# The last eight tiles in another order: channel halves of the spectrum, ranks from the logits, gated rows by tiles

**Trace summary.** One profiled execution on the slowest core, in us unless ns is written; L12 is line 12 of the kernel. 1 busy time (PEld: TensorE's weight loads), 2 busy tenths in 40 slices (PEclk: granted clock), 3 DMA queues, 4 the chain that ended last, 5 costly groups with the idle time before them and its releaser, 6 DMA issues.

```text
span 1249.4 us, 21119 instructions
## 1 busy us (share of the span) xinstructions
PE 1226.5 (98%) x8163; PEld 1200.4 (96%) x8163; DVE 861.1 (69%) x2557; ACT 587.9 (47%) x1110; POOL 404.2 (32%) x463
## 2 busy tenths in 40 slices
PE   5999999999999999999999999999999999999997
PEld 5999999999999999999999999999999999999986
DVE  6467676677666677666677666677666677666676
ACT  5644454444454444454444444444444444444432
POOL 4622332322332322332322332322332322332310
PEclk9999999999999999999999999999999999999999
DMA  7111111011111011111011111011111011110001
GB/s 244 39 39 52 51 48 42 16 49 52 51 44 46 14 51 51 52 42 48 14 52 51 52 39 51 14 52 51 52 39 51 14 52 51 52 39 16 14 13 34
DMA packets 23470, 57.26 MB, mean 46 GB/s; under 512 B 2825, under 2 KB 18506, under 8 KB 19402
## 3 DMA queue, kind: packets, MB, share of 16 engines
q1 hardware_dynamic: 22554, 55.13, 12.7%
q10 hardware_dynamic: 816, 0.79, 0.2%
HBM read 43.07 MB, written 12.85 MB: 45 GB/s over the span
## 4 chain that ended last, share of the span: by engine, by line
PE 95%; DVE 3%; ACT 1%; POOL 0%; DMA 0%; issue 0%; DVEq 0%; POOLq 0%
PE rotating L1237 17%; PE rotating L1239 17%; PE rotating L1238 17%; PE rows_ps L1237 10%; PE rows_ps L1238 10%; PE rows_ps L1239 10%; PE turn L1480 5%; PE turn L1464 2%; PE turn L1276 2%; PE rows_ps L1285 2%; PE turn L1237 1%; PE turn L1238 1%; PE turn L1239 1%; PE rotating L1345 1%; POOL w_l L434 0%; DMA prod<-dram_tok_w 0%
## 5 line engine op out<-in xcount | busy, mean ns | idle before, releaser
L575 ACT ACTIVATE gelu<-rotating,biases 128x392 f32<-128x392 f32 x256 | 149.1, 583 | 203.6 <-PE rotating L1239 203.5
L468 POOL TENSOR_TENSOR folded<-modulated 128x196 f32<-128x196 f32 x63 | 38.1, 604 | 558.0 <-DVE modulated L979 558.0
L455 POOL TENSOR_TENSOR gelu_l<-gelu,gelu_h 128x784 fp32r<-128x784 f32 x62 | 117.4, 1894 | 223.4 <-DVE norm L962 197.4
L440 POOL TENSOR_TENSOR patches_l<-patches,patches_h 128x384 fp32r<-128x384 f32 x186 | 184.8, 1023 | 0.3 <-ACT patches_h L533 0.3
L1237 PE MATMUL rotating<-gelu_h,w_h 128*128 128x392 f32 x512 | 177.7, 347 | 0.0
L1237 PE MATMUL rotating<-x_h,w_h 128*128 128x392 f32 x512 | 177.2, 346 | 0.0
L1239 PE MATMUL rotating<-x_h,w_l 128*128 128x392 f32 x512 | 174.7, 341 | 0.0
L1238 PE MATMUL rotating<-x_l,w_h 128*128 128x392 f32 x512 | 174.6, 341 | 0.0
L1238 PE MATMUL rotating<-gelu_l,w_h 128*128 128x392 f32 x512 | 174.3, 340 | 0.0
L1239 PE MATMUL rotating<-gelu_h,w_l 128*128 128x392 f32 x512 | 174.0, 340 | 0.0
L1237 PE MATMUL rows_ps<-tokw_h,patches_h 128*128 128x256 f32 x576 | 165.3, 287 | 7.6 <-POOL patches_l L446 7.6
(11 more groups left out here) (259 smaller groups left out, 2922.8 us busy)
## 6 DMA issues: line engine op xcount, KB each, us to landing
patches<-dram_x_rest SPq DMA_DIRECT2D x31, 1152.0 KB, 5.1
out<-h_sb SPq DMA_DIRECT2D x30, 384.0 KB, 2.9
patches<-dram_x_first SPq DMA_DIRECT2D x3, 384.0 KB, 5.1
h_sb<-dram_x_second SPq DMA_DIRECT2D x1, 768.0 KB, 8.4
prod<-dram_tok_w ACTq DMA_DIRECT2D x2, 256.0 KB, 5.6
gelu<-dram_w SPq DMA_DIRECT2D x1, 512.0 KB, 6.7
out<-h_sb SPq DMA_DIRECT2D x1, 512.0 KB, 2.9
out<-h_sb SPq DMA_DIRECT2D x2, 256.0 KB, 2.2
```

What stands on the lines that cost most here:

```text
L440: pool.tensor_tensor(patches_l[:, k, :], patches[:, k, :], patches_h[:, k, :].bitcast(F32), ALU.subtract).then_inc(pool_patches_lo, 1)
L455: pool.tensor_tensor(gelu_l[:, 2 * j:2 * j + 2, :], gelu[:, 2 * j:2 * j + 2, :], gelu_h[:, 2 * j:2 * j + 2, :].bitcast(F32), ALU.subtract)\
L468: pool.tensor_tensor(folded[:, m, 0, :, 1:NF], fwd, back, ALU.add)
L575: act.activation(gelu[:, k, :], bank(g + 1, UP[k])[:, 0:GT], ACT.Gelu, bias=b1_bias[:, k:k + 1]).then_inc(act_gelu, 1)
```

**Timings so far.**

| | us |
|---|---|
| median of 3 runs | 1251.4 (1250.5 to 1251.81) |
| the profiled execution | 1251.14 |
| its span in the trace | 1249.4 |
| PE busy in the span | 1226.5 (98%) |
| DVE busy in the span | 861.1 (69%) |
| from the end of the last MLP product (1212.5) to the end of the span | 36.9 |

**Task.**

```python
h = patches(x) @ W
# mixer, on n = layernorm(h)
x_proj = n @ in_w + in_b
mod = gelu(n @ mod_w1 + mod_b1) @ mod_w2 + mod_b2          # 256 -> 1024 -> 256
y = irfft(rfft(x_proj * mod, axis=tokens) * rfft(kernel))   # 196 tokens
h = h + y @ out_w + out_b
# feed-forward, on n = layernorm(h)
base = n @ base_W.T + base_b ;  shared = (n @ shared_A.T) @ shared_B.T
gate = softmax(n @ router_W.T + router_b)                   # 6 experts
sparse = top-2 of gate, divided by (their sum + 1e-6)
routed = sum_e sparse_e * ((n @ routed_A[e].T) @ routed_B[e].T)   # rank 16
h = h + base + shared + routed
```

**Modification.**

- The first quad's mixer product is put ahead of all of the last MLP product instead of behind its first two blocks; its statistics are interleaved with its additions, and the modulation and fold of the last half no longer stand inside the layer norm's chain but behind it.
- The spectrum of the last pair is done by channel halves. VectorE does the products of both halves and the sums of half 1, GpSimd the sums of half 0. The inverse DFT, the sine copy, y and the output product follow by halves, in other PSUM banks. ScalarE's exponential stands between the two sine copies.
- The transposes of the first quad's normalised tiles stand ahead of the DFT; three `keep_clock` groups of 5, 1 and 1 matmuls became one of 1, and the two groups of 2 in the second quad are gone.
- The ranks of the experts are taken from the logits, ahead of the exponential's result. The softmax is no longer divided out: the weight is exp / (sum of the two + 1e-6 * sum of all). The chain of 11 links behind the exponential becomes 3 for the ranks and 5 behind it.
- The last multiplication of the gate is done for each tile by one instruction with the tile's scale as a scalar; the transposes start by tile, the copies by pairs.
- In the second quad the normalised tiles are split evenly between VectorE and ScalarE (2 and 2 instead of 3 and 1), and so are the copies of the transposed tiles. The first quad's results are added behind VectorE's copy.

```diff
 # VectorE
-            layer_norm_scales(GROUPS + 1, stats, slice(0, 2), 2, meanwhile=lambda: (modulate(last, 1), last_fold()))
+            layer_norm_scales(GROUPS + 1, stats, slice(0, 2), 2)
+            modulate(last, 1)
+            last_fold()
             quad_normalise(0, (0, 1))
             last_fold_lo()
-            last_products()
-            spectrum_of_y(last)
+            half_products(0)
+            half_products(1)
             quad_logits(0)
-            whole_y(last)
+            whole_y_half(0)
+            quad_ranks(0)
+            whole_y_half(1)
             last_y_lo()
-            quad_gate(0)
+            quad_weights_of(0)
             quad_mixer(1, 1, 0)
             quad_stats(1, 1, 0)
+            quad_gated_rows(0)
             quad_mixer(1, 0, 1)
             stats = quad_stats(1, 0, 1)
             layer_norm_scales(GROUPS + 2, stats, slice(0, 2), 2)
-            quad_normalise(1, (0, 1, 2))
-            quad_finish(0)
+            quad_normalise(1, (0, 1))
+            last_quad_tokens_out()
+            quad_finish(0, 0)
+            quad_finish(0, 1)
             quad_logits(1)
-            quad_gate(1)
-            quad_gated_out()
-            quad_finish(1)
+            quad_ranks(1)
+            quad_weights_of(1)
+            quad_gated_rows(1)
+            last_quad_gated_out()
+            quad_finish(1, 0)
+            quad_finish(1, 1)
...
+            def half_products(m):
+                y_re, y_im, p_re, p_im = (channels(a, x, m) for a in (spec_y, prod) for x in range(2))
+                k_re, k_im = (channels(spec_k, x, m) for x in range(2))
+                x_re, x_im = (channels(turn, x, m) for x in range(2))
+                dve.wait_ge(pe_dft, GROUPS)
+                dve.tensor_tensor(y_re, x_re, k_re, ALU.mult)
+                dve.tensor_tensor(p_im, x_re, k_im, ALU.mult)
+                dve.wait_ge(pe_dft, GROUPS + 1)
+                dve.tensor_tensor(p_re, x_im, k_im, ALU.mult)
+                dve.tensor_tensor(y_im, x_im, k_re, ALU.mult).then_inc(dve_half_spec, 1)
+                if m == 1:
+                    dve.wait_ge(dve_half_spec, 2)
+                    dve.tensor_tensor(y_re, y_re, p_re, ALU.subtract)
+                    dve.tensor_tensor(y_im, y_im, p_im, ALU.add).then_inc(dve_half_spec, 1)
...
+            def quad_ranks(q):
+                logits = room.wide[:, 0]
...
+                quad_link(q, 4, dve.tensor_tensor(room.cmp[:, 0], other, own, ALU.subtract))
+                quad_link(q, 5, dve.tensor_tensor(flat(1), flat(0), room.thr, ALU.is_gt))
+                quad_link(q, 6, dve.tensor_reduce(room.wide[:, 3], room.cmp[:, 1], AX_X, ALU.add))
+            def quad_weights_of(q):
...
+                quad_link(q, 7, dve.scalar_tensor_tensor(out=wide(4), in0=wide(3), scalar=1.5, in1=wide(1),
+                                                         op0=ALU.is_lt, op1=ALU.mult), wait=False)
+                quad_link(q, 8, dve.tensor_reduce(small(1), room.wide[:, 1], AX_X, ALU.add))
+                quad_link(q, 9, dve.tensor_reduce(small(3), room.wide[:, 4], AX_X, ALU.add))
+                quad_link(q, 10, dve.scalar_tensor_tensor(out=small(4), in0=small(1), scalar=GATE_EPS, in1=small(3),
+                                                          op0=ALU.mult, op1=ALU.add))
+                quad_link(q, 11, dve.reciprocal(small(5), small(4)))
+            def quad_gated_rows(q):
+                for t in range(QUAD):
...
+                    dve.scalar_tensor_tensor(out=room.gated[:, t, :].rearrange("p (e r) -> p e r", r=RANK),
+                                             in0=hidden, scalar=room.small[:, 5, t:t + 1], in1=chosen, op0=ALU.mult,
+                                             op1=ALU.mult).then_inc(dve_tile_gated, 1)
 # GpSimd
+            def half_spectrum():
+                pool.wait_ge(quad_ones_row, 1)
+                pool.wait_ge(dve_half_spec, 1)
+                for x, op in ((0, ALU.subtract), (1, ALU.add)):
+                    pool.tensor_tensor(channels(spec_y, x, 0), channels(spec_y, x, 0), channels(prod, x, 0), op)\
+                        .then_inc(pool_half_spec, 1)
 # ScalarE
+            quad_normalise(0, (2, 3))
             last_fold_hi()
-            quad_normalise(0, (2, 3))
-            quad_tokens_out(0)
+            first_quad_tokens_out()
+            act.wait_ge(pe_idft, DH * last + 1)
+            y_sine_half(0)
             quad_exp(0)
-            y_sine(last)
+            act.wait_ge(pe_idft, DH * last + 2)
+            y_sine_half(1)
             last_y_hi()
             first_quad_gated_out()
-            quad_normalise(1, (3,))
-            quad_tokens_out(1)
+            quad_normalise(1, (2, 3))
+            last_quad_tokens_out()
             quad_exp(1)
             last_quad_gated_out()
 # TensorE
-            mlp_down(last, 1, (0, 1))
             pe.wait_ge(dve_result, last - 1)
             pe.wait_ge(dve_y_lo, DH * last)
             first_quad_out()
-            mlp_down(last, 1, range(2, HC))
+            mlp_down(last, 1, range(HC))
...
             last_turn_fold()
-            keep_clock(free, 5)
+            first_quad_turn_x2()
+            keep_clock(free, 1)
             last_dft()
-            quad_turn_x2(0)
-            keep_clock(free, 1)
-            quad_routes_products(0)
-            keep_clock(free, 1)
-            inverse_dft(last)
+            first_quad_routes()
             quad_base_products(0, (0,))
+            pe.wait_ge(pool_half_spec, 2)
+            last_inverse_dft(0)
+            pe.wait_ge(dve_half_spec, 3)
+            last_inverse_dft(1)
             pe.wait_ge(dve_mod, DH * last + 2)
             last_quad_out()
             quad_base_products(0, (1, 2))
...
-            keep_clock(rows_ps[:, 1], 2)
-            quad_turn_x2(1)
-            quad_routes_products(1)
+            last_quad_turn_x2()
+            last_quad_routes()
             quad_base_products(1, range(QUAD))
-            keep_clock(rows_ps[:, 1], 2)
-            quad_turn_gated(1)
-            quad_routed(1)
+            pe.wait_ge(dve_quad_h, 4)
+            quad_turn_gated(1, 0)
+            quad_turn_gated(1, 1).then_inc(pe_quad_turned, 1)
+            quad_turn_gated(1, 2)
+            quad_turn_gated(1, 3).then_inc(pe_quad_turned, 1)
```

More of the change, by code:

```diff
@@ L202, in quad_norm, with channels @@
             return norm2[:, t, :] if t < TILES else x_proj[:, 0, 0:DIM]
+        def channels(spectrum, x, m):
+            return spectrum[0:NF, x, :].rearrange("p (i c) -> p i c", i=PAIR)[:, :, m * P:(m + 1) * P]
         y_sin = prod[:, :, :].rearrange("p a n -> p (a n)")[:, 0:DH * PAIR * NF]\
@@ L222, in tower_program @@
                        for ps in (rows_ps[:, 2], rotating[:, 1])]
+        last_inverted = [ps.rearrange("p (i x t) -> p i x t", i=PAIR, x=2) for ps in (rows_ps[:, 1, :], turn[:, 1, :])]
+        last_y_sin = folded[:, :, :, :, :].rearrange("p m x i t -> p (m x i t)")[:, 0:DH * PAIR * NF]\
+            .rearrange("p (m i t) -> p m i t", m=DH, i=PAIR)
+        last_turn = [turn[:, n, :].rearrange("p (m t) -> p m t", m=DH) for n in range(2)]
         quad_base = ((rotating[:, 0], rows_ps[:, 0]), (turn[:, 0], turn[:, 1]))
         quad_turned = ((rotating[0:ROUTED, 2, 0:BANK // 2], rotating[0:ROUTED, 2, BANK // 2:BANK]),
-                       (rows_ps[0:ROUTED, 1, 0:BANK // 2], rotating[0:ROUTED, 1, 0:BANK // 2]))
+                       (rows_ps[0:ROUTED, 1, 0:BANK // 2], rotating[0:ROUTED, 2, 0:BANK // 2]))
         inverted = turn[:, :, :].rearrange("p m (i x t) -> p m i x t", i=PAIR, x=2)
@@ L279, in tower_program @@
         dve_last_fold = sem("dve_last_fold")
-        QUAD_GATE = GATE_STEPS - EXP_STEPS + 3
+        dve_half_spec = sem("dve_half_spec")
+        pool_half_spec = sem("pool_half_spec")
+        dve_quad_x2 = sem("dve_quad_x2")
+        dve_tile_gated = sem("dve_tile_gated")
+        QUAD_GATE = 11
         pe_quad_out = sem("pe_quad_out")
@@ L517, in _ @@
             pool.memset(quad_ones, 1.0).then_inc(quad_ones_row, 1)
+            half_spectrum()
         @block.scalar
@@ L625, in quad_normalise, with first_quad_tokens_out, last_quad_tokens_out @@
                 ins.then_inc(act_quad_norm, 1)
-            def quad_tokens_out(q):
+            def first_quad_tokens_out():
                 for m in range(DH):
-                    act.wait_ge(pe_quad_turn, DH * q + m + 1)
-                    act.activation(quad_x2[q][:, m, :], quad_turn[q][:, m, :], ACT.Copy).then_inc(act_quad_x2, 1)
+                    act.wait_ge(pe_quad_turn, m + 1)
+                    act.activation(quad_x2[0][:, m, :], quad_turn[0][:, m, :], ACT.Copy).then_inc(act_quad_x2, 1)
+            def last_quad_tokens_out():
+                act.wait_ge(pe_quad_turn, DH + 2)
+                act.activation(quad_x2[1][:, :, 2 * TILE:], last_turn[1], ACT.Copy).then_inc(act_quad_x2, 1)
             def quad_exp(q):
@@ L1100, in quad_normalise, with last_quad_tokens_out, quad_link @@
```

(144 more changed lines are left out.)

22 lines of the change are left out of this document (13 added, 9 removed).

**Outcome.** The kernel needs nearly the same time, 0.26% less.

The kernel after takes 1247.78 us (median of 8 runs, 1247.35 to 1249.04) against 1251.34 us (1250.17 to 1251.81): 3.56 us less in the medians. The ratio over all runs is 0.9974 with a 95% interval of 0.9963 to 0.9984 (by the medians alone 0.9972). The span of the profiled execution fell from 1249.4 to 1245.7 us.

The account below looks back on a forecast made before the run. Behind the last MLP product one latency-bound chain, mostly on VectorE, was taken as the bound. Terms 1.9 + 0.6 + 0.7 + 0.3 = 3.5 us gave 1247.9 us, between 1246.6 and 1250.4.

Parts of the forecast that it names:

- The modulation of the second half: Last pair, as the MLP ends: with the first quad's product earlier, starts at about 1212.7 instead of 1213.41, 0.7 us.
- The lead at the second layer norm: Second quad's layer norm, behind the first gate: starts about 1.9 us earlier than before, the gains ahead of it included.
- Splitting the second quad's tiles evenly and sharing the copies: Between second layer norm and second logits: two normalised tiles instead of three on VectorE, copies shared, saving 0.6 us.
- The second gate: From about 1238.6 to 1242.85 before: five short links fewer behind a rank step that hides the exponential, saving 0.7 us.
- pairwise copies: Second gate: pairs overlap copies with transposes for 0.3 us, the base products of 3.64 us ending just in time.
- The reason that was wrong: Spectrum to y: halves and GpSimd's share bring the inverse DFT forward about 1.6 us; 0.6 us survive at second y.
- the table load: ScalarE: the exponential's load, 1.28 us, before in idle time, falls between the two sine copies and holds second y back.
- The strongest rival: Second quad, TensorE without fillers: half clock, routes, base and routed products twice as long, 1252 us; no separate chance given.

**Why the prediction was right, and where one of its reasons was not.**

The prediction was 1247.9 us, and 1247.78 us were measured. Its sum was 3.5 us. In the traces, the path from the modulation of the last pair's first half (1205.61 us in both) to the last addition to the result got 3.65 us shorter (36.79 against 40.44 us), and the medians differ by 3.56 us. Ahead of that path the two kernels do the same work.

**Main cause.** The end of the kernel is one chain, in large part of short dependent VectorE instructions, and the change takes links out of it or moves them into waits. The largest piece is the gate. The five links now left behind the exponential took 0.93 us where ten took 2.50 us, and the ranks are worked out while VectorE waits for the second sine copy. With this algebra alone put back, and all else as after the change, the kernel took 1251.19 us, as much as before the change (1251.06 us beside it). Of the 3.37 us that this cost in the trace, 2.2 us are the chain itself (1.52 us in the first gate, 0.67 us from the second logits on). The other 1.2 us are TensorE's clock, which was granted at 0.50 for most of the second quad's transposes and routes; the kernel before kept 1.00 there, so that the two times agree is partly chance.

**The terms.** The modulation of the second half was forecast to start at about 1212.7 and started at 1212.64 instead of 1213.41. With two blocks of the last MLP product put back ahead of the mixer product it started 0.86 us later, and the end came 0.88 us later: what is lost at the head of this chain is lost at its end. The lead at the second layer norm was forecast as 1.9 us and was 2.0. Splitting the second quad's tiles evenly and sharing the copies was put at 0.6 us between layer norm and logits. It measured 0.36 us between the traces (4.65 against 4.29 us), and 0.30 us when put back alone. This term was sized too large: the transposes start 0.42 us earlier behind the normalisation (0.79 against 1.21 us), but from there to the routes it takes 1.44 us against 1.40, so the shared copies gave nothing. The second gate was put at 0.7 us and gave 0.94; pairwise copies at 0.3 us and gave 0.35. That two misses of about 0.24 us cancelled is luck.

**The reason that was wrong.** The prediction let the channel halves and GpSimd's share bring the inverse transform forward by 1.6 us, and left 0.6 us of it for the second half of y, behind the table load between the sine copies. Both numbers came: the inverse transform started 1.59 us earlier (1220.24 against 1221.83), and y 0.65 us earlier. But the halves have no part in the 0.65 us. With spectrum, y and output product put back to wholes, the inverse transform started only 0.73 us later and y came 0.12 us earlier, not later. All of the 0.65 us come from the earlier start of the modulation (0.77 us). The halves earn their gain one step further on, where two output products are left behind the last half of y instead of four: 0.82 us in the trace. The prediction had no term for this wait. The table load did land between the copies and took what the halves had won. The Trainium skill ("ScalarE: Activation LUTs", What ACT_TABLE_LOAD costs) measured about 1283 ns for the load and 1380 ns for a drain with it. This trace agrees on the load, 1.28 us, but the exponential starts 1.65 us after the copy ahead of it started and 1.31 us after it ended, so the drain doesn't show here, and the measurement decides.

**The strongest rival.** It was that TensorE, with fewer filler matmuls, would idle and be granted half its clock, for 1252 us. It did not come about: the engine stood still for 1.36 us before the second quad's transposes, and the granted clock stayed 1.00. Such a fall is close by, though. With the old gate chain the clock was 0.50 from about 1234.1 to 1237.5 us, and from the normalisation to the logits it took 5.48 us instead of 4.29. That is 1.2 us, not the 4 us of the rival, since in that trace the clock was back before the base products. The Trainium skill ("TensorE: Matmul & The Clock Gate", Part 1) gives two states, 2.4 GHz when busy and 1.2 GHz when idle; the trace agrees, with 1.00 and 0.50. The length of the wait ahead of the transposes does not decide: with the old gate chain it was 1.81 us, but with three tiles normalised on VectorE and one on ScalarE it was 1.79 us, and the clock stayed at 1.00. A group of two fillers beside the old gate chain did not reliably prevent the fall: the profiled execution still fell to 0.50, over the routes, which took 3.27 us.

**Do the parts add up?** Stage by stage between the two traces, they do. The earlier modulation gives 0.77 us, y loses 0.12, the gate's algebra gives 1.57 in the first quad and about 0.72 in the second, the even split 0.36, and the end behind the second gating 0.35. Gating the rows tile by tile works both ways. It saves one link of 0.22 us in each gate, since the tile's scale goes in as a scalar, but in the first quad it takes VectorE 0.89 us (1226.84 to 1227.73) where one instruction took 0.47 (1227.88 to 1228.35). Together this is 3.67 us, against 3.65 measured. The 0.82 us of the halves is not in this list, and is not to be added to the gate's 1.52. Without the halves VectorE waited 0.97 us for the output product behind the short gate. With the old gate it reached the first addition of that product at 21.35 us behind the start of the path, when even the undivided output product is already there (20.64 us). So the halves let the shorter gate's gain be collected. With both put back the first addition would come only about 1.4 us later, an estimate from these traces (21.35 - 0.12 - 19.83 us) that no run tested. The tile-by-tile gating, the pairwise copies, GpSimd's share of the spectrum and the place of the transposes ahead of the DFT were not tried alone.

The two removed filler groups of the second quad explain no gain by themselves. Put back, they cost 0.46 us after the change, because TensorE's base products now end last ahead of the gated transposes; in the kernel before, VectorE's gate ended later than the fillers and hid them.

**What to carry to other kernels.**

In a tail where nothing overlaps, count the dependent links: each small VectorE instruction took about 0.2 us with its wait for 4 to 24 elements, and 0.35 us for 144, so algebra that drops links, or needs only inputs that are there before a wait, was worth more here (2.2 us) than splitting big operations (0.8 us). When a split starts a stage earlier, look which input of the next stage comes last: here y did not come earlier by it, and the gain lay in how little was left to do after its last piece. Parts that feed the same wait do not add up: what one is worth depends on the other. Compare short stages from a row near them that the change does not touch: in one run a loss of 0.88 us was hidden in the total, because everything from the first 55 us on had come 0.9 to 1.0 us early.

**What the runs showed of the hardware that was not expected.**

With the old gate chain put back, a delay of 1.5 us on VectorE cost 2.7 us at the second logits, because TensorE's clock was granted at 0.50 for some 3.4 us. The length of TensorE's last wait ahead of it does not tell the cases apart. The clock fell behind a wait of 1.81 us, and behind one of 1.32 us that followed a filler (there only 2.0 us after the wait had ended). It did not fall behind waits of 1.36 us after the change and of 1.79 us with the uneven split. Both traces in which it fell have a wait at a place where no other trace has one: with the old gate chain TensorE stands still for 0.66 us, for the first quad's gated rows, which ends 5.5 us before the later wait does. Whether that decides it was not tested, and the cause stays open.
